# Two-layer AdaLN transformer on 8 cores: token means, own norm and last additions of attention 0

### What does this kernel compute?

```python
h = _layernorm(x) * (1 + ca) + sa
x = x + ga * _L0_attn_ref(h, ...)       # 16 heads, causal, 1024 tokens, all 4 batches
h = _layernorm(x) * (1 + cb) + sb
x = x + gb * _L0_ffn_ref(h, ...)
#   logits = h @ gate_weight.T; kth_val = sorted(all logits of 4 batches)[k]; 8 experts
...
def _layernorm(x, axis=-1, eps=1e-05):
    m = jnp.mean(x, axis=axis, keepdims=True)
    v = jnp.var(x, axis=axis, keepdims=True)
    return (x - m) / jnp.sqrt(v + eps)
```

### What was edited?

Three things. The token means of finished batches are no longer scaled by -1/128 on VectorE: ScalarE squares the sum minus 128 times the token, and the root later divides by 128 cubed. The four steps of the own norm move from slots 26, 27, 30 and 31 to slots 22, 23, 26 and 27. In slot 31 VectorE does the ten additions and the multiply by the inverse sums; GpSimd does none. The order of jobs of TensorE and ScalarE is otherwise the same.

```diff
+LAST_SLOT = BATCH * PAIRS - 1
...
-OWN_JOBS = {LATE_BATCH * PAIRS + 2: "own_mean", LATE_BATCH * PAIRS + 3: "own_var",
-            LATE_BATCH * PAIRS + 6: "own_norm", LATE_BATCH * PAIRS + 7: "own_high"}
+OWN_JOBS = {LATE_BATCH * PAIRS - 2: "own_mean", LATE_BATCH * PAIRS - 1: "own_var",
+            LATE_BATCH * PAIRS + 2: "own_norm", LATE_BATCH * PAIRS + 3: "own_high"}
...
-                            ins = nc.scalar.activation(centred4[:, k, :], src[:, 0, k * P:(k + 1) * P], ACT.Square, bias=mean4[:, k:k + 1],
+                            ins = nc.scalar.activation(centred4[:, k, :], src[:, 0, k * P:(k + 1) * P], ACT.Square, scale=-float(CH), bias=sum4[:, k:k + 1],
...
                 for u in range(2, NU):
+                    if i == LAST_SLOT:
+                        break
...
+            def normalise(i):
+                dve.wait_ge(o_taken, i)
+                dve.wait_ge(inverse_ready, i)
+                if i > 1:
+                    dve.wait_ge(job_ready, turns[i - 1][("out",)].done)
+                nc.vector.tensor_tensor(normed[:], o_raw[:], inverse[:], ALU.mult).then_inc(normed_ready, 1)
+
+            def last_addition(i, u):
+                _, c, q0, n, _ = unit(u)
+                if c == 0:
+                    dve.wait_ge(pv_done, 2 * (NU * i + 1))
+                dve.wait_ge(added, ADDS * i + u - 2)
+                dve.wait_ge(probs_ready, NU * i + u + 1)
+                acc = total[i % 2][:, :, q0:q0 + n]
+                so_far = probs_of(i, 1) if u == 2 else acc
+                nc.vector.tensor_tensor(acc, so_far, probs_of(i, u), ALU.add).then_inc(added, 1)
...
-                    link(nc.vector.tensor_reduce(mean4[:], turned_x, AX_X, ALU.add))
-                    nc.vector.tensor_scalar(mean4[:], mean4[:], -1.0 / CH, None, ALU.mult).then_inc(mean4_ready, 1)
+                    nc.vector.tensor_reduce(sum4[:], turned_x, AX_X, ALU.add).then_inc(sum4_ready, 1)
...
+                    if x == ("sum",) and i == LAST_SLOT:
+                        normalise(i)
+                    if x[0] == "score" and x[1] >= 2 and i == LAST_SLOT:
+                        last_addition(i, x[1])
...
-                    nc.scalar.activation(deviation[:, 0:EARLY], chip.token_squares[:], ACT.Sqrt, bias=chip.eps[:, 0:1], scale=1.0 / CH)
+                    nc.scalar.activation(deviation[:, 0:EARLY], chip.token_squares[:], ACT.Sqrt, bias=chip.eps[:, 0:1], scale=1.0 / CH ** 3)
```

More of the change, by code:

```diff
@@ L747, in attention0 @@
         gate_centred = sb("gate_centred", [P, BATCH, EXPERTS], F32)
-        mean4 = sb("mean4", [P, CHUNK // P], F32)
+        sum4 = sb("sum4", [P, CHUNK // P], F32)
         centred4 = sb("centred4", [P, CHUNK // P, CH], F32)
@@ L771, in attention0 @@
         high_ready, low_ready = sem("high_ready"), sem("low_ready")
-        mean4_ready = sem("mean4_ready")
+        sum4_ready = sem("sum4_ready")
         own_centred_ready, own_square_ready, own_turned_ready, own_deviation_ready = (
@@ L1025, in slot @@
                         _, batch, c = x
-                        act.wait_ge(mean4_ready, 2 * batch + c + 1)
+                        act.wait_ge(sum4_ready, 2 * batch + c + 1)
                         for k in range(CHUNK // P):
                             at = batch * OWN_TILES + c * (CHUNK // P) + k
-                            ins = nc.scalar.activation(centred4[:, k, :], src[:, 0, k * P:(k + 1) * P], ACT.Square, bias=mean4[:, k:k + 1],
+                            ins = nc.scalar.activation(centred4[:, k, :], src[:, 0, k * P:(k + 1) * P], ACT.Square, scale=-float(CH), bias=sum4[:, k:k + 1],
                                                        accum_out=chip.token_squares[:, at:at + 1])
```

### What does the profiler show before the change?

How to read it: one execution, slowest core, us unless ns; L and a number is a source line. 1 busy time by engine, 2 the same in 40 slices (tenths; PEclk the granted TensorE clock), 3 DMA queues, 4 the chain that set the end, 5 groups by cost and what they waited for, 6 DMA issues and landing times. The chain is left out here.

```text
span 1305.7 us, 25195 instructions; the slowest of 8 cores (1301.1 to 1305.7 us)
## 1 busy us (share of the span) xinstructions
PE 1195.9 (92%) x9681; PEld 523.8 (40%) x9681; DVE 897.5 (69%) x2154; ACT 728.7 (56%) x963; POOL 871.5 (67%) x607
## 2 busy tenths in 40 slices
PE   1499999999999999999999999999989997888887
PEld 1244444444444444444444444444434434111243
DVE  2857777677777677777777776677526887878245
ACT  2266565556656565545555544665556773267686
POOL 1456888867778768767658776656874761994066
PEclk9899999999999999999999999999988999579999
DMA  7000000000000000000000000000000002120000
GB/s 238 26 10 9 10 9 10 17 9 10 9 10 17 10 1 2 2 1 2 2 1 2 1 2 1 2 2 1 2 1 1 1 1 91 56 58 16 1 1 9
DMA packets 11371, 21.22 MB, mean 16 GB/s; under 512 B 1116, under 2 KB 5468, under 8 KB 10996
## 3 DMA queue, kind: packets, MB, share of 16 engines
q1 hardware_dynamic: 7092, 17.51, 4.3%
q10 hardware_dynamic: 4160, 2.10, 0.6%
HBM read 19.34 MB, written 0.26 MB: 15 GB/s over the span
## 5 line engine op out<-in xcount | busy, mean ns | idle before, releaser
L1143 POOL TENSOR_TENSOR total<-total,probs 128x1024 f32<-128x1024 f32 (+3 forms) x288 | 471.6, 1638 | 22.2 <-issue 0.4
L1004 ACT ACTIVATE probs<-pair_banks 128x1024 f32<-128x1024 f32 (+3 forms) x352 | 268.1, 791 | 164.8 <-PE pair_banks L870 133.6
L881 PE MATMUL o<-probs,values 128*64 128x512 f32 (+3 forms) x1408 | 255.5, 488 | 0.0
L1222 DVE CUSTOM_DVE_ANT_0 masked<-pair_banks,consts_sb 128x256 bf16<-128x256 f32 (+3 forms) x512 | 220.4, 487 | 44.5 <-PE pair_banks L910 44.5
L1143 POOL TENSOR_TENSOR total<-probs 128x1024 f32<-128x1024 f32 x32 | 75.4, 2357 | 222.1 <-ACT probs L1004 208.0
L1225 DVE TENSOR_REDUCE maxima<-pair_banks 128x2 f32<-128x1024 f32 x128 | 155.6, 1216 | 73.9 <-PE pair_banks L910 73.7
L1653 POOL TENSOR_TENSOR hidden_low<-active,hidden_high 128x512 f16<-128x512 f32 x100 | 116.7, 1172 | 56.1 <-ACT hidden_high L1620 50.3
L853 PE MATMUL pair_banks<-q_high,k_high 64*128 64x512 f16 (+3 forms) x768 | 127.2, 328 | 0.7 <-DVEq L1213 0.7
L881 PEld LDWEIGHTS o<-probs,values 128*64 128x64 f32 x1408 | 82.4, 136 | 111.8 <-issue 93.1
L857 PE MATMUL pair_banks<-q_low,k_high 64*128 64x512 f16 (+3 forms) x768 | 125.1, 323 | 0.0
L855 PE MATMUL pair_banks<-q_high,k_low 64*128 64x512 f16 (+3 forms) x768 | 125.1, 323 | 0.0
(11 more groups left out here) (338 smaller groups left out, 2333.9 us busy)
## 6 DMA issues: line engine op xcount, KB each, us to landing
w_raw<-in_w SPq DMA_DIRECT2D x16, 256.0 KB, 2.7
mlp_raw<-in_up SPq DMA_DIRECT2D x9, 256.0 KB, 2.7
mlp_raw<-in_down SPq DMA_DIRECT2D x9, 256.0 KB, 2.7
xT<-in_xT SPq DMA_DIRECT2D x1, 2048.0 KB, 19.7
tokens<-in_L_attn_x ACTq DMA_DIRECT2D x3, 512.0 KB, 26.4
w_qkv_raw<-in_w_qkv SPq DMA_DIRECT2D x3, 512.0 KB, 15.7
rope_sb<-in_rope SPq DMA_DIRECT2D x1, 1536.0 KB, 7.7
wmod<-in_wmod SPq DMA_DIRECT2D x1, 768.0 KB, 10.2
```

The source lines that it names most:

```text
L881: pe.matmul(o_psum[DH0 * s:DH0 * (s + 1), c, q0 - c * CHUNK:q0 - c * CHUNK + n], v[i % 2][:, j, s, :], probs_of(i, u)[:, s, :], start=(j = ...
L1004: nc.scalar.activation(probs_of(i, u), src[:, :, 0:unit(u)[3]], ACT.Exp, scale=SCALE).then_inc(probs_ready, 1)
L1143: nc.gpsimd.tensor_tensor(acc, so_far, probs_of(i, u), ALU.add).then_inc(added, 1)
L1222: nc.vector.tensor_tensor_reduce(masked[turn.bank][:, s, here], src[:, s, here], const(chip, "mask_strip")[:, CHUNK - n:], 1.0, LOWEST, AL ...
```

### How long did it take before?

| | |
|---|---|
| three runs, us | 1309.85, 1474.34, 1307.37 |
| profiled execution, us | 1307.75 |
| its span on the slowest core, us | 1305.7 (cores 1301.1 to 1305.7) |
| mean granted clock of TensorE | 0.967 to 0.969 |
| busy share PE, DVE, ACT, POOL | 92%, 69%, 56%, 67% |
| attention 0 ends, experts 0 starts at, us | 959.5, 959.9 |
| granted clock in 930 to 955, 955 to 960, 960 to 967, 967 to 980 us | 1.00, 0.83, 0.64, 1.00 |

### Faster or slower?

Change in run time: -1.3%.

| | before | changed |
|---|---|---|
| median of all runs, us | 1310.59 (4 runs) | 1292.53 (4 runs) |
| ratio of the comparable runs | | 0.9874, 95% interval 0.9831 to 0.9916 |
| profiled execution, us | 1307.75 | 1296.87 |
| its span on the slowest core, on all cores, us | 1305.7, 1301.1 to 1305.7 | 1295.1, 1284.2 to 1295.1 |
| mean granted clock of TensorE | 0.967 to 0.969 | 0.967 to 0.979 |

The change makes the kernel 1.3% faster, some 16.5 us of 1308. Disturbed runs, with one die over 1% slower than the other at a lower clock or a time over 1.5% above the fastest of the kernel, are left out of all ratios and counts of cores here; the others are called comparable. The changed kernel's cores lie wider apart than before, and its profiled run is the slowest of its four; the median core went from 1303.5 to 1288.1 us.

What follows compares the result with a forecast made beforehand. The prediction took TensorE to bound attention 0, working nearly without a break. Its terms -7.5 + 1 + 2.4 - 3.9 - 2 gave -10 from about 1308, so 1298 us, range 1291 to 1306.

Steps and rivals of the forecast that it cites:

- Token means, -7.5 us: Attention 0: without the scaling, TensorE's 8.7 us of waits in six slots fall to about 0.2 us per slot, -7.5.
- The us that was to come back as a wait for GpSimd's sums: Attention 0, one slot that also has GpSimd's token norms: about 1 us returns as a wait for its sums, +1.
- Own norm, +2.4 us: Slot 26: a 4.1 us chain stands ahead of the update freeing the next k product's bank, about 1.8 us slack, +2.4.
- Last slot, -3.9 us: End of attention 0: VectorE's additions keep pace at 1.22 us per 128x1024, block ends at about 955.7 us, -3.9.
- Clock at the start of experts 0, -2 us: Start of experts 0: with the gap nearly gone the clock holds, first down product some 2 us sooner after start, -2.
- Sum: -7.5 + 1 + 2.4 - 3.9 - 2 = -10: Whole kernel: token means, returned wait, own norm, last slot and experts' start add to -10 from about 1308, 1298 us.
- The strongest way to the other side: Last slot: additions cost 2.47 us, closing matmuls run late and cold, scaling's gain vanishes: 1316 us; over 2% slower, chance 0.02.

### Why the prediction held in the total, and where it fell short

The forecast was 1298 us, within 1291 to 1306; the kernel took 1292.5, 1.3% (16.5 us) less than before where 10 were forecast. The main cause of the outcome is the end of TensorE's idle time between attention 0 and experts 0, together with an attention 0 that is 4.4 to 6.2 us shorter. Before, the block's end waited for GpSimd and TensorE stood still for 4.3 us. With that pause put back into the changed kernel, everything else as changed, the gain is gone: ratio 0.9998 (0.9979 to 1.0017) against 0.9874. Of that, 4.0 us are the later start of experts 0. Most of the remainder is a granted clock of 0.81 that half of the cores (32 of 64) then show from about 985 us to the start of attention 1. Such cores end 12 us later, and the slowest core sets the time; the cores without it still gained 9.2 us.

With the pause put back but TensorE working through it, on matmuls that nobody reads, the ratio is 0.9922 (0.9890 to 0.9953), and none of 64 cores had the long stretch at 0.81. This suggests that about 10 us (0.76% of 1308) hang on TensorE not idling there, rather than on the earlier start. But that run was on another chip, where 0.81 came in short stretches of 5 to 15 us, so the split between idleness and start is not shown.

By stages, most cores gained 4.4 to 6.2 us in attention 0, 4.0 between the first closing matmul and experts 0, 2.4 up to the first down product and 3.3 in the rest of experts 0: 14 to 16 us. The first three stages were in the forecast, the last was not. That the total fell inside the range is in part luck: its lower bound lay only 1.5 us below the result, and that the 0.81 stayed away, which decides over 12 us, was no part of the reasoning.

Point by point:

- **Token means, -7.5 us.** Held in attention: TensorE's wait for ScalarE's squares fell from 8.7 to 1.0 us, and with this part alone attention 0 became 7.6 to 8.0 us shorter on every core. A stretch of 3.4 us at half clock, after one of these waits, is gone with it and is part of that. The us that was to come back as a wait for GpSimd's sums is hardly seen (5.3 us before, 5.7 with this part alone, 4.8 in the changed kernel).
- **Own norm, +2.4 us.** Held: one new wait of 2.1 us for VectorE's update of x. With the own norm back in its old slots that wait is gone, and attention is 1.7 us shorter than on four cores of the changed kernel and 3.4 us shorter than on the other four, which run at half clock for 3.4 us after the wait.
- **Last slot, -3.9 us.** Held: from the first closing matmul to experts 0 it takes 3.5 instead of 7.5 us. VectorE's additions took 1.22 us for 128x1024 with GpSimd idle, as taken from a row of the start of the kernel. The additions account for about half of it and the own low part's earlier place for the other half: with the additions alone back on GpSimd the stage takes 5.4 us.
- **Clock at the start of experts 0, -2 us.** Held: first down product 5.2 instead of 7.5 to 7.7 us after the start.
- **"Sum: -7.5 + 1 + 2.4 - 3.9 - 2 = -10".** Here it missed. The sum ends at the first down product and takes everything behind it as unchanged. But the rest of experts 0, with no work taken away, went from 116.4 to 113.1 us on most cores, because TensorE spends less time there at half clock: about 10 us of it on core 3 before, 3.6 us on core 0 after, by the granted clock of their windows. Why there are fewer such stretches isn't settled. It is not the pause alone: with the token-mean part alone and the pause in place, two cores took 113.1 and 114.8 us.
- **Parts that add up.** The sum also takes it that each saving arrives by itself. With the token-mean part alone, 7.6 to 8.0 us shorter in attention, the kernel gained 0.15% (ratio 0.9985, 0.9975 to 0.9995), 2 us. Half of its cores (34 of 72) had the long stretch at 0.81, which the kernel before hardly shows (6 of 168) and the changed kernel not at all (0 of 32), and such cores end 12 us later.

What stays open is when the long stretch at 0.81 comes. It is counted here by a core's mean granted clock under 0.962. In the two kernels with a short attention and the pause of 4.3 us, 66 of 136 cores had it. In the four with a short attention and 2.2 us of idleness or less it was 0 of 136, but 88 of these were on the other chip. One more run of the changed kernel with the own norm back, at 1309.67 us, had two pairs of cores at 0.946 to 0.961 without any pause. The kernel before has the same pause and had 6 of 168 cores so on one chip and 4 of 96 on the other, and with its pause filled 14 of 80, at a ratio of 1.0008. So idle time at this place is neither the only condition nor enough alone.

The strongest way to the other side, additions at 2.47 us and closing matmuls that run late, did not happen; it needed GpSimd busy in a slot in which the change leaves it idle. The danger that was really there was another one: the same savings with the pause left in gave nothing (ratio 0.9998).

### What carries over to other kernels?

When an engine is idle at a block's end, ask what TensorE's clock does after it, and follow the granted clock to the end of the next stage and not only to its first products: here putting 4.3 us of idleness back cost the whole gain of 16.5. Do not sell savings on a long TensorE-bound stage by their sum until the stage behind it is looked at core by core, as the slowest core sets the time and one pair of cores at a lower clock is enough. A short VectorE instruction on a critical chain beside a busy GpSimd is to be priced by its measured mean, not by its size.

### What did the runs show of the hardware?

- A third level of the granted clock, 0.81, beside 1.00 and 0.50 (2.4 and 1.2 GHz). On one chip it came, where it came in experts 0, for some 120 us (core 0 with the pause put back: a mean of 0.81 from 986 to 1110 us); on another, in two traces, only for 5 to 15 us at a time. At it the 512-column products of experts 0 start every 0.26 us, where they start every 0.216 us at full clock. From the timeline of core 0 in the run with the pause put back:

```profile
996.52 0.44 PE L1585 MATMUL y<-hidden_high,w12T 128*128 128x512 f16 x1
996.78 0.44 PE L1586 MATMUL y<-hidden_high,w12T 128*128 128x512 f16 x1
997.05 0.43 PE L1589 MATMUL y<-hidden_low,w12T 128*128 128x512 f16 x1
```

  The long stretch was granted to pairs of neighbouring cores (0 and 1, 2 and 3, and so on): in all comparable runs, every one of the 45 pairs that had a core under 0.962 had both there. The Trainium skill, in "TensorE: Matmul & The Clock Gate", Seeing it yourself, tells of such a 13/16 clock as a peak-current limit that takes the whole die. The level fits; here often only two cores of a die had the long stretch (cores 6 and 7 of the second die, not 4 and 5, in the profiled run of the token-mean part alone), so on the extent the measurement decides.
- After 4.3 us of idleness TensorE's clock was at half in the first products of experts 0 in every trace that has the pause, after 0.3 us in none, after 2.2 us on four cores of eight. The Trainium skill, in "TensorE: Matmul & The Clock Gate", What's actually happening, says that "the default state is throttled, and activity releases the throttle"; these starts agree (with the pause put back the products of core 0 go from 0.63 us each to 0.38 us while TensorE works on).
- VectorE's scaling of 128x4 numbers took 171 to 2236 ns beside GpSimd, the reduction before it 692 ns each of the six times. Its multiply of 128x1024 took 2.44 to 2.47 us beside GpSimd, its additions 1.22 us with GpSimd idle. The Trainium skill, in "SBUF — State Buffer", Who interferes with whom, says that a `tensor_scalar` can take both of VectorE's ports and then waits for the whole of a GpSimd instruction, that a `tensor_tensor` with two inputs in SBUF meets GpSimd's reads, and that a `tensor_reduce` never does; all three agree with these rows.
